# Crossing features 0 to 7 with every later row, and a share of the sums on VectorE, in a factorization tower kernel

## Chip, core and metric

The kernel runs on one core of a Trainium2 chip. The metric is the device time of one execution in microseconds (us). TensorE (PE) multiplies matrices, VectorE (DVE), ScalarE (ACT) and GpSimd (POOL) work on rows of 128 partitions, SyncE (SP) issues loads.

## What is computed

For each of 2048 samples, 32 ids pick 32 embedding rows of 64 values. For each of the 496 pairs i < j a 64 x 64 matrix is put between row i and row j; the 32 plain sums of the rows, the 496 pair values and 16 dense features are the input of a three layer tower.

```python
z = jnp.sum(x, axis=-1)
outer = jnp.einsum('bpd,pde,bpe->bp', x[:, II, :], kernels, x[:, JJ, :])
h = jnp.concatenate([z, outer, dense_ctx], axis=1)
h = jnp.maximum(h @ W_top1 + b_top1, 0.0)
h = jnp.maximum(h @ W_top2 + b_top2, 0.0)
y = h @ W_top3
```

All data are 32 bit floats.

## The kernel before

The batch is cut in 8 chunks of 256 samples (two tiles of 128). Two chunks make a stack, and one tower runs per stack. A row m is the feature pair (2m, 2m + 1), 16 rows in all; a quad is two rows, 8 quads to a chunk.

GpSimd gathers the embedding rows, 8 indirect DMAs per quad (L380). Quads 0 and 1, features 0 to 7, land in `octet`, the others in three slots of `x_rows`. TensorE turns a quad (L405, four transposes into the one bank `ps_x`), ScalarE copies it to `x_sb` (`copy_x`, L618), and VectorE forms its plain sums (`sum_z`, L556) into `extra_sb`.

The pairs are done in two ways:

- A plain unit takes two lefts against a row of rights for all 256 samples. Stage 1 (`stage1`, L440) is four matmuls into one of three PSUM slots `ps_t`. VectorE multiplies by the right rows into `product` (`multiply`, L567; 128x1024 in one instruction, or two of 128x512 where a unit has the row's own pair). Stage 2 (`stage2`, L473) sums over the partitions with a `selector` matrix into `ps_z`, in bursts of three or four units; 16 units fill a tile of `z`, which ScalarE copies (`copy_z`, L631) before the next tile opens.
- A cross unit takes features 0 to 7 against one row for one tile of 128 samples. It is two matmuls (`stage1_cross`, L457) into one of the same PSUM slots, one VectorE product of 128x1024 (`multiply_cross`, L588) into one of three slots of `cross_product`, and 16 sums over 64 values on ScalarE (`sum_cross`, L636, in two halves), each an ACTIVATE that copies and accumulates into one column of `cross_sb`. There is no stage 2.

`CROSS_ROWS` names the rows that meet features 0 to 7 crosswise: eight of them, so 16 cross units and 48 plain units (`NU`) a chunk. Each cross row saves two plain units and costs two cross units. The cross sums of a stack, 128 columns, are turned once (`turn_cross`, L423), as are the dense features and plain sums (`turn_extra`, L415), and both are input tiles of layer 1 beside the three `z` tiles.

`whole_order` (L135) writes one order of events that every engine follows, each taking its own events from it. A user is a unit or a cross unit, and a PSUM slot is reused by the third user after. A burst comes three users (`LAG`) behind its last unit, the halves of a cross sum three and four users behind their cross unit. `cross_at` (L130) puts a cross unit at every third plain unit; in chunk 0 it also waits for its quad, and two may follow each other. Behind each burst one turn of a later quad or, if none is due (`TURN_AT`), one step of a tower is put (`settle`, L165). In chunk 0 the turns stand where `TURN_FIRST` says, quad q right behind the second unit of quad q - 1 for q from 4 on. So a chunk whose predecessor closed a stack (2, 4, 6) carries nearly the whole tower, and the next carries its last two or three steps. The last tower stands at the end (`TAIL`), and one part of its layer 1 ("h1 begin") ahead of the last burst.

SP loads the kernels of the plain units (`k_sb`, 12 blocks of four units) and of the cross units (`kc_sb`, 4 blocks of two rows) in the order of use, behind turns 1 to 5 of chunk 0 (L352 to 357), then the tower's weights.

Of the kernel before, what the change touches and what calls it, by code (L numbers as in the profile page):

```python
# [5 lines left out]
ALU = mybir.AluOpType  # L6
AXIS = mybir.AxisListType
# [4 lines left out]
P = 128  # L12
# [47 lines left out]
XSLOTS = 12  # L60
ZSLOTS = 4

BURST_SIZES = (4, 3, 3, 3, 3)
ZGROUPS = 64
ZFULL = 4 * NU // ZGROUPS
CROSS_BANK, EXTRA_BANK = ZFULL, ZFULL + 1
ZBANKS = ZFULL + 2
ZBURSTS = len(BURST_SIZES)
BURSTS = ZFULL * ZBURSTS
EXTRA = DENSE + FEATURES  # L70

K_ORDER = (*range(ZFULL), EXTRA_BANK, CROSS_BANK)
# [15 lines left out]
AHEAD = 4  # L88


def burst_units(k):

    tile, b = divmod(k, ZBURSTS)
    first = tile * (ZGROUPS // 4) + sum(BURST_SIZES[:b])
    return first, first + BURST_SIZES[b]


def burst_of(v):

    return next(k for k in range(v // (ZGROUPS // 4) * ZBURSTS, CHUNKS * BURSTS) if v < burst_units(k)[1])  # L100


def unit_row(u):
# [127 lines left out]
def program(nc, ids, dense, tables, kg, kc, w1, w2, columns, y):  # L231
    ctx = ExitStack()
    with ctx:
# [92 lines left out]
        @block.sync  # L326
        def _(sp):
            def load_k(b):
                n = KBLOCK * 2 * P
                sp.dma_start(k_sb[:, b * KBLOCK:(b + 1) * KBLOCK, :, :].rearrange("p u h n -> p (u h n)"),  # L330
                             kg[:, b * n:(b + 1) * n]).then_inc(k_loaded[b], 16)

            def load_kc(b):
                n = 2 * OCTET * D
                sp.dma_start(kc_sb[:, 2 * b:2 * b + 2, :].rearrange("p m n -> p (m n)"),
                             kc[:, b * n:(b + 1) * n]).then_inc(kc_loaded[b], 16)

# [12 lines left out]
            sp.dma_start(ids_sb[:, 1:STACKS, :].rearrange("p c n -> p (c n)"),  # L350
                         ids[:, n:STACKS * n]).then_inc(ids_in[1], 16)
            for q in range(1, 6):  # L352
                sp.wait_ge(aux_filled, AUX[("turn", q)] + 1)
                load_k(2 * q)
                load_k(2 * q + 1)
                if q != 2:
                    load_kc(max(0, q - 2))
            sp.dma_start(w1_sb[:], w1.rearrange("(k p) n -> p k n", p=P)).then_inc(weights_in, 16)
            sp.dma_start(w2_sb[:], w2.rearrange("(k p) n -> p k n", p=P)).then_inc(weights_in, 16)
            sp.dma_start(columns_sb[:], columns).then_inc(weights_in, 16)  # L360
            for s in range(STACKS):
                load_dense(s)
# [33 lines left out]
        def _(pe):  # L396
# [17 lines left out]

            def turn_extra(s):  # L415
                pe.wait_ge(dense_in[s % 2], 16 * (s // 2 + 1))
                pe.wait_ge(z_summed, 2 * (s + 1) * QUADS)
                aux_free(("extra", s))
                for t in range(STILES):
                    ins = pe.transpose(ps_x[:, t * P:(t + 1) * P], extra_sb[:, s % 2, t, :], ident[:])  # L420
                ins.then_inc(aux_filled, 1)

            def turn_cross(s):  # L423
                pe.wait_ge(cross_summed, 2 * 2 * CROSS * (s + 1))
                aux_free(("cross turn", s))
                bank = aux_bank(("cross turn", s))
                for t in range(STILES):
# [44 lines left out]

            def stage2(k):  # L473
                first, end = burst_units(k)
                pe.wait_ge(product_ready, end)
                if k % ZBURSTS == 0 and k > 0:
                    pe.wait_ge(z_copied, k // ZBURSTS)
                for v in range(first, end):
                    pair = v % (ZGROUPS // 4)
                    for n in range(4):  # L480
                        ins = pe.matmul(ps_z[32 * n:32 * n + 32, :], selector[:, 30 - 2 * pair:62 - 2 * pair],  # L481
                                        product[:, v % PSLOTS, n, :],
                                        start=(pair == 0), stop=(pair == ZGROUPS // 4 - 1))
# [71 lines left out]
        def _(dve):  # L555
# [44 lines left out]
            dve.wait_ge(selector_set, 1)  # L600
# [4 lines left out]
            for event in ORDER:  # L605
# [3 lines left out]
                    multiply(event[1])  # L609
                elif event[0] == "cross":  # L610
                    multiply_cross(event[1])

        @block.scalar
        def _(act):
# [49 lines left out]
            for event in ORDER:  # L664
# [85 lines left out]
```

## Time and profile before

| | before |
|---|---|
| median of three runs | 847.76 us (847.72 to 849.45) |
| the profiled execution | 847.72 us |
| its span | 846.0 us |
| mean granted clock | 0.992 |
| TensorE busy | 806.3 us (95%) |
| VectorE busy | 634.2 us (75%) |
| ScalarE busy | 561.2 us (66%) |
| GpSimd busy | 484.8 us (57%) |

The span runs from the first to the last recorded instruction. Busy is the time in which an engine had an instruction running, so overlapping instructions count once: a VectorE product lasts 1.21 us, but the next may start before its end. A row of the timeline or the chain gives the start, the length, the engine, the line of the kernel, the operation with its output and input, and how many instructions are merged. A plain matmul of these 32 bit operands counts twice in the matmul counts, once per pass.

### The profile page before, as it was taken

The numbers are of one execution on the slowest core, as the hardware profiler recorded it, in microseconds if no ns is written. First come the engines' busy times: TensorE is split into PE (matmuls) and PEld (weight loads), VectorE is DVE, ScalarE is ACT, GpSimd is POOL, SyncE is SP. The second block draws the span as 40 slices with busy tenths as digits, with TensorE's granted clock in tenths as the row PEclk, the third lists the DMA queues.
The fourth block names the chain that finished last, engine by engine and source line by source line (L and its number), as shares of the span: only waits on it lengthen the run. The fifth ranks groups of instructions, "written<-read, shape, count | busy, mean of one in ns | idle before, by whom it ended". The sixth has DMA issues, their size and how long they took to land.

```text
span 846.0 us, 20852 instructions
## 1 busy us (share of the span) xinstructions
PE 806.3 (95%) x7232; PEld 496.3 (59%) x7232; DVE 634.2 (75%) x644; ACT 561.2 (66%) x4221; POOL 484.8 (57%) x518
## 2 busy tenths in 40 slices
PE   0489999999999999999999999999999999999998
PEld 0346566666665656666665565666666555566653
DVE  0358899999885777799987675799997677779950
ACT  0044997787776666687777665688776765578762
POOL 6777777777777635774777615577477723510000
PEclk9879999999999999999999999999999999999999
DMA  2456111111111100110111100011011100100000
GB/s 82 150 177 193 29 27 28 28 28 28 30 28 28 26 14 19 28 28 20 25 28 28 26 5 21 23 28 28 18 25 28 27 13 14 22 6 2 2 1 0
DMA packets 22553, 28.77 MB, mean 34 GB/s; under 512 B 10784, under 2 KB 11568, under 8 KB 22448
## 3 DMA queue, kind: packets, MB, share of 16 engines
q0 software_dynamic: 16384, 16.81, 8.9%
q1 hardware_dynamic: 6032, 10.62, 3.8%
q8 instruction: 57, 0.93, 0.5%
q14 instruction: 48, 0.39, 0.2%
q10 hardware_dynamic: 32, 0.01, 0.0%
HBM read 27.40 MB, written 0.01 MB: 32 GB/s over the span
## 4 chain that ended last, share of the span: by engine, by line
PE 92%; POOL 4%; issue 2%; ACT 1%; DMA 1%; DVE 0%; POOLq 0%; DVEq 0%
PE ps_t L453 41%; PE ps_z L481 21%; PE ps_t L469 13%; PE ps_x L497 7%; PE ps_x L412 4%; PE ps_x L510 3%; POOL x_rows L380 3%; POOL octet L380 2%; PE ps_t L497 2%; PE ps_t L510 1%; ACT cross_product L646 0%; DMA x_rows<-tbl,ids_sb 0%; PE ps_x L420 0%; DMA ids_sb<-ids 0%; PE ps_x L428 0%
## 5 line engine op out<-in xcount | busy, mean ns | idle before, releaser
L646 ACT ACTIVATE cross_product<-cross_product 128x64 f32<-128x64 f32 x2048 | 490.6, 244 | 23.5 <-DVE cross_product L596 19.7
L380 POOL DMA_INDIRECT x_rows<-tbl,ids_sb x384 | 362.9, 945 | 216.6 <-issue 111.8
L584 DVE TENSOR_TENSOR product<-ps_t,x_sb 128x1024 f32<-128x1024 f32 x320 | 380.1, 1217 | 126.3 <-PE ps_t L453 126.2
L646 ACT ACTIVATION_READ_ACCUMULATOR cross_product<-cross_product 128x1 f32 x2048 | 388.7, 190 | 0.0
L453 PE MATMUL ps_t<-x_sb,k_sb 64*128 64x256 f32 x3072 | 385.0, 388 | 1.3 <-issue 0.7
L453 PEld LDWEIGHTS ps_t<-x_sb,k_sb 64*128 64x128 f32 x3072 | 286.2, 187 | 113.5 <-issue 53.7
L481 PE MATMUL ps_z<-product,selector 128*32 128x256 f32 x3072 | 191.2, 384 | 0.0
L596 DVE TENSOR_TENSOR cross_product<-ps_t,octet 128x1024 f32<-128x1024 f32 x128 | 155.2, 1213 | 6.4 <-PE ps_t L469 4.5
L481 PEld LDWEIGHTS ps_z<-product,selector 128*32 128x32 f32 x3072 | 87.8, 109 | 103.3 <-DVE product L584 29.5
L380 POOL DMA_INDIRECT octet<-tbl,ids_sb x128 | 121.2, 947 | 41.0 <-issue 37.5
L469 PE MATMUL ps_t<-kc_sb,x_sb 64*128 64x512 f32 x512 | 133.9, 602 | 0.0
L625 ACT COPY x_sb<-ps_x 128x512 f32<-128x512 f32 x64 | 37.5, 585 | 110.0 <-PE ps_x L412 110.0
L580 DVE TENSOR_TENSOR product<-ps_t,x_sb 128x512 f32<-128x512 f32 x64 | 43.6, 681 | 19.6 <-PE ps_t L453 19.6
L469 PEld LDWEIGHTS ps_t<-kc_sb,x_sb 64*128 64x128 f32 x512 | 48.9, 189 | 11.8 <-DVE product L584 3.5
L652 ACT ACTIVATE h_sb<-ps_x,columns_sb 128x512 f32<-128x512 f32 x13 | 8.9, 687 | 67.6 <-PE ps_x L497 67.6
L581 DVE TENSOR_TENSOR product<-ps_t,x_sb 128x512 f32<-128x512 f32 x64 | 43.5, 679 | 0.0
L412 PE MATMUL ps_x<-ident,x_rows 128*128 128x128 f32 x192 | 32.0, 290 | 11.3 <-DMA x_rows<-tbl,ids_sb 11.3
L412 PEld LDWEIGHTS ps_x<-ident,x_rows 128*128 128x128 f32 x192 | 20.4, 142 | 30.9 <-issue 18.0
L563 DVE TENSOR_REDUCE extra_sb<-x_rows 128x8 f32<-128x512 f32 x48 | 32.4, 674 | 7.6 <-DMA x_rows<-tbl,ids_sb 7.6
L497 PE MATMUL ps_x<-z_sb,w_sb 128*128 128x512 f32 x78 | 37.1, 610 | 0.0
L412 PE MATMUL ps_x<-ident,octet 128*128 128x128 f32 x64 | 11.4, 304 | 23.9 <-DMA octet<-tbl,ids_sb 23.9
L563 DVE TENSOR_REDUCE extra_sb<-octet 128x8 f32<-128x512 f32 x16 | 10.8, 675 | 21.9 <-DMA octet<-tbl,ids_sb 21.9
(38 smaller groups left out, 155.2 us busy)
## 6 DMA issues: line engine op xcount, KB each, us to landing
k_sb<-kg SPq DMA_DIRECT2D x12, 512.0 KB, 4.6
x_rows<-tbl,ids_sb POOLq DMA_INDIRECT x384
octet<-tbl,ids_sb POOLq DMA_INDIRECT x128, 2.4
kc_sb<-kc SPq DMA_DIRECT2D x4, 512.0 KB, 5.6
w_sb<-w SPq DMA_DIRECT2D x1, 1280.0 KB, 9.6
w_sb<-w SPq DMA_DIRECT2D x1, 512.0 KB, 10.9
y<-y_sb ACTq DMA_DIRECT2D x16, 0.5 KB
ids_sb<-ids SPq DMA_DIRECT2D x1, 192.0 KB, 4.7
```

The lines of the kernel that those rows point to most:

```text
L380: nc.gpsimd.indirect_dma_start(rows[:, t, f * D:(f + 1) * D], None, tables[4 * q + f], bass.IndirectOffsetOnAxis(ap=ids_sb[:, c // 2, n:n ...
L412: ins = pe.transpose(ps_x[:, at:at + P], rows[:, t, 2 * r * D:2 * (r + 1) * D], ident[:])
L453: ins = pe.matmul(ps_t[:, bank + side, h * CHUNK:(h + 1) * CHUNK], k_sb[rows, u, h, :], x_row(c, left // 2)[rows, :], start=True, stop=True)
L469: ins = pe.matmul(ps_t[:, bank + side, :], x_row(c, m)[rows, t * P:(t + 1) * P], kc_sb[rows, at, :], start=True, stop=True)
L481: ins = pe.matmul(ps_z[32 * n:32 * n + 32, :], selector[:, 30 - 2 * pair:62 - 2 * pair], product[:, v % PSLOTS, n, :], start=(pair == 0), ...
L497: ins = pe.matmul(bank, w1_sb[:, k, n * P:(n + 1) * P], z_tile(k, s), start=(k == tiles[0] == K_ORDER[0]), stop=(k == tiles[-1] and tiles ...
L563: dve.tensor_reduce(extra_sb[:, c // 2 % 2, t:t + TILES, at:at + 4], rows.rearrange("p t (f d) -> p t f d", d=D), AXIS.X, ALU.add).then_in ...
L580: dve.tensor_tensor(product[:, v % PSLOTS, 0:2, :], terms[:, 0:2, :], x_sb[:, slot, :, :], ALU.mult)
L581: ins = dve.tensor_tensor(product[:, v % PSLOTS, 2:4, :], terms[:, 2:4, :], right.to_broadcast([P, 2, CHUNK]), ALU.mult)
L584: ins = dve.tensor_tensor(product[:, v % PSLOTS, :, :], terms, right.to_broadcast([P, 4, CHUNK]), ALU.mult)
L596: dve.tensor_tensor(cross_product[:, v % CSLOTS, :, :], ps_t[:, bank:bank + 2, :], right, ALU.mult).then_inc(cross_product_ready, 1)
L646: ins = act.activation(terms, terms, ACT.Copy, accum_out=cross_sb[:, s % 2, c % 2 * TILES + t, at:at + 1])
```

## The change

All twelve rows from 4 on become cross rows, so a chunk has 24 cross units and 40 plain units. Twelve cross rows have 192 sums. `sum_place` puts the sums of the first four cross rows (`SURPLUS`) into 64 columns of `extra_sb` behind the dense features and plain sums, the other 128 into `cross_sb`. The rows of the first weight matrix are laid out to match, and the count of input tiles stays at five.

Of every six cross units the last (`vector_sums`) is summed by VectorE in one `tensor_reduce` of 128x1024 to 16 columns, at the place of the first half of its cross sum in the order; ScalarE sums the other five as before. The new semaphore `cross_reduced` counts the reductions, and those who waited for sums alone now wait for both counts; `turn_extra` waits for the sums that lie in its tile.

The three z tiles are now filled by 16, 16 and 8 units in 16 bursts a chunk of three or two units. Cross units are paced at 5/3 plain units (in chunk 0 too, there also behind the quad's first unit), and the turns are due at earlier units of the now shorter chunk. SP's loop runs to turn 6 and loads two plain blocks fewer and two cross blocks more.

```diff
-CROSS_ROWS = (4, 5, 10, 11, 12, 13, 14, 15)
+CROSS_ROWS = tuple(range(OROWS, ROWS))
+VECTOR_EVERY = 6
...
+SURPLUS = NCROSS - P // (2 * OCTET)
...
-BURST_SIZES = (4, 3, 3, 3, 3)
+BURST_SIZES = ((3, 3, 3, 3, 2, 2), (3, 3, 3, 3, 2, 2), (3, 3, 2))
...
-TURN_AT = {4: 0, 5: 6, 6: 13, 7: 19, 8: 25, 9: 31, 10: 37, 11: 42}
+TURN_AT = {4: 0, 5: 5, 6: 10, 7: 15, 8: 20, 9: 25, 10: 30, 11: 35}
...
+def sum_place(at, half, f):
+
+
+    n = (2 * at + half) * OCTET + f - SURPLUS * 2 * OCTET
+    return (CROSS_BANK, n) if n >= 0 else (EXTRA_BANK, EXTRA + SURPLUS * 2 * OCTET + n)
+
+
+def vector_sums(v):
+
+    return v % VECTOR_EVERY == VECTOR_EVERY - 1
...
 def cross_at(c, n):
 
-    return max(quad_start(CROSS_ROWS[n // TILES] // 2), 3 * n) if c == 0 else 3 * n
+    return max(quad_start(CROSS_ROWS[n // TILES] // 2), 5 * n / 3) if c == 0 else 5 * n / 3
...
-            for q in range(1, 6):
+            for q in range(1, 7):
                 sp.wait_ge(aux_filled, AUX[("turn", q)] + 1)
-                load_k(2 * q)
-                load_k(2 * q + 1)
+                for b in (2 * q, 2 * q + 1):
+                    if b < KBLOCKS:
+                        load_k(b)
                 if q != 2:
                     load_kc(max(0, q - 2))
+            load_kc(CBLOCKS - 1)
...
             def turn_extra(s):
                 pe.wait_ge(dense_in[s % 2], 16 * (s // 2 + 1))
+
+                done = (2 * s + 1) * CROSS + SURPLUS * TILES
+                pe.wait_ge(cross_summed, 2 * (done - vector_count(done)))
+                pe.wait_ge(cross_reduced, vector_count(done))
...
             def turn_cross(s):
-                pe.wait_ge(cross_summed, 2 * 2 * CROSS * (s + 1))
+                done = 2 * CROSS * (s + 1)
+                pe.wait_ge(cross_summed, 2 * (done - vector_count(done)))
+                pe.wait_ge(cross_reduced, vector_count(done))
...
-                if v >= CSLOTS:
-                    dve.wait_ge(cross_summed, 2 * (v - CSLOTS + 1))
+                if v >= CSLOTS and vector_sums(v - CSLOTS):
+                    dve.wait_ge(cross_reduced, vector_count(v - CSLOTS + 1))
+                elif v >= CSLOTS:
+                    dve.wait_ge(cross_summed, 2 * (v - CSLOTS + 1 - vector_count(v - CSLOTS + 1)))
...
+            def reduce_cross(v):
+                c, n = divmod(v, CROSS)
+                at, t = divmod(n, TILES)
+                s = c // 2
+                dve.wait_ge(cross_product_ready, v + 1)
+                if s >= 2 and c % 2 == 0 and n == VECTOR_EVERY - 1:
+                    dve.wait_ge(aux_filled, AUX[("cross turn", s - 2)] + 1)
+                bank, first = sum_place(at, 0, 0)
+                sums = cross_sb if bank == CROSS_BANK else extra_sb
+                dve.tensor_reduce(sums[:, s % 2, c % 2 * TILES + t, first:first + 2 * OCTET],
+                                  cross_product[:, v % CSLOTS, :, :].rearrange("p s (f d) -> p s f d", d=D),
+                                  AXIS.X, ALU.add).then_inc(cross_reduced, 1)
...
+                elif event[0] == "cross sum" and vector_sums(event[1]) and event[2] == 0:
+                    reduce_cross(event[1])
...
-                elif event[0] == "cross sum":
+                elif event[0] == "cross sum" and not vector_sums(event[1]):
                     sum_cross(event[1], event[2])
```

## Rows read from the trace of the kernel before

**Rows 1.** The page: shares of the span in the chain that ended last, by engine.
```profile
PE 92%; POOL 4%; issue 2%; ACT 1%; DMA 1%; DVE 0%; POOLq 0%; DVEq 0%
```

**Rows 2.** Busy time per engine by stretch, from one chunk's first opening burst to the next's.
```profile
core 0: us, PE busy (x) PEld busy (x) DVE busy (x) ACT busy (x) POOL busy (x), PEclk, DMA share, GB/s
141.42:227.84 86.42, 86.42 (x866) 55.99 (x864) 79.02 (x82) 67.53 (x523) 65.39 (x70) 1.00 0.12 28
227.84:337.02 109.18, 109.18 (x922) 65.53 (x920) 79.01 (x82) 71.46 (x530) 67.38 (x72) 1.00 0.11 23
337.02:427.52 90.50, 90.50 (x891) 57.86 (x889) 79.03 (x82) 68.50 (x525) 60.46 (x65) 1.00 0.11 25
```

**Rows 3.** Chain in order of time, a turn and one cycle: start us, us, what.
```profile
99.08 0.59 PE ps_x L412 x4
...
809.12 1.93 PE ps_t L453 x16
811.05 0.86 PE ps_t L469 x4
811.91 0.86 PE ps_t L453 x8
812.77 1.43 PE ps_z L481 x24
```

**Rows 4.** VectorE timeline back to back, then the page's group of the z sums.
```profile
88.77 4.61 DVE L584 TENSOR_TENSOR product<-ps_t,x_sb 128x1024 f32<-128x1024 f32 x4
93.29 0.68 DVE L580 TENSOR_TENSOR product<-ps_t,x_sb 128x512 f32<-128x512 f32 x1
93.89 0.68 DVE L581 TENSOR_TENSOR product<-ps_t,x_sb 128x512 f32<-128x512 f32 x1
94.49 1.21 DVE L584 TENSOR_TENSOR product<-ps_t,x_sb 128x1024 f32<-128x1024 f32 x1
...
L563 DVE TENSOR_REDUCE extra_sb<-x_rows 128x8 f32<-128x512 f32 x48 | 32.4, 674 | 7.6 <-DMA x_rows<-tbl,ids_sb 7.6
```

**Rows 5.** VectorE timeline in chunk 1, instructions behind a burst; brackets: idle before, releaser.
```profile
213.56 2.36 DVE L584 TENSOR_TENSOR product<-ps_t,x_sb 128x1024 f32<-128x1024 f32 x2 [0.46 <-PE ps_t L453]
...
218.64 0.69 DVE L580 TENSOR_TENSOR product<-ps_t,x_sb 128x512 f32<-128x512 f32 x1 [0.46 <-PE ps_t L453]
```

**Rows 6.** ScalarE: sums in the chain, a copy in the timeline, waits (total, times, longest).
```profile
83.70 3.83 ACT cross_product L646 x32
...
401.40 0.59 ACT L625 COPY x_sb<-ps_x 128x512 f32<-128x512 f32 x1 [2.69 <-PE ps_x L412]
401.88 0.26 ACT L646 ACTIVATE cross_product<-cross_product 128x64 f32<-128x64 f32 x1
...
ACT x_sb L625 <- PE ps_x L412: 110.0, 56, 14.1
```

**Rows 7.** TensorE timeline, turns of quads 2 to 5 of chunk 0.
```profile
34.96 0.66 PE L412 MATMUL ps_x<-ident,x_rows 128*128 128x128 f32 x4 [3.02 <-DMA x_rows<-tbl,ids_sb]
...
45.02 1.11 PE L412 MATMUL ps_x<-ident,x_rows 128*128 128x128 f32 x4 [7.54 <-DMA x_rows<-tbl,ids_sb]
...
55.00 0.66 PE L412 MATMUL ps_x<-ident,x_rows 128*128 128x128 f32 x4 [0.79 <-DMA x_rows<-tbl,ids_sb]
...
66.81 0.66 PE L412 MATMUL ps_x<-ident,x_rows 128*128 128x128 f32 x4
```

**Rows 8.** Stretches of 4 us in chunk 0, columns as in rows 2.
```profile
36.00:40.00 4.00, 1.15 (x8) 0.76 (x8) 1.29 (x2) 0.24 (x1) 2.83 (x4) 0.67 0.82 277
...
44.00:48.00 4.00, 2.98 (x10) 1.62 (x12) 0.69 (x1) 0.59 (x1) 3.09 (x4) 0.50 0.28 59
48.00:52.00 4.00, 4.00 (x38) 1.35 (x34) 2.45 (x2) 2.02 (x16) 3.08 (x4) 0.63 0.97 375
```

**Rows 9.** VectorE timeline in chunk 0, a cross product that waits for ScalarE.
```profile
87.63 1.23 DVE L596 TENSOR_TENSOR cross_product<-ps_t,octet 128x1024 f32<-128x1024 f32 x1 [1.88 <-ACT cross_product L646]
```

More of the change, by code:

```diff
@@ L61 @@
 ZSLOTS = 4
-BURST_SIZES = (4, 3, 3, 3, 3)
+BURST_SIZES = ((3, 3, 3, 3, 2, 2), (3, 3, 3, 3, 2, 2), (3, 3, 2))
 ZGROUPS = 64
-ZFULL = 4 * NU // ZGROUPS
+ZFULL = len(BURST_SIZES)
 CROSS_BANK, EXTRA_BANK = ZFULL, ZFULL + 1
 ZBANKS = ZFULL + 2
-ZBURSTS = len(BURST_SIZES)
-BURSTS = ZFULL * ZBURSTS
+BURSTS = sum(len(sizes) for sizes in BURST_SIZES)
 EXTRA = DENSE + FEATURES
@@ L85, with z_place @@
 TOWER = [("extra",), ("cross turn",), ("h1", 0), ("h1", 1), ("h1", 2), ("h1", 3), ("h2", 0), ("h2", 1), ("y",)]
-TURN_AT = {4: 0, 5: 6, 6: 13, 7: 19, 8: 25, 9: 31, 10: 37, 11: 42}
+TURN_AT = {4: 0, 5: 5, 6: 10, 7: 15, 8: 20, 9: 25, 10: 30, 11: 35}
 AHEAD = 4
+def z_place(k):
+    c, b = divmod(k, BURSTS)
+    tile = 0
+    while b >= len(BURST_SIZES[tile]):
+        b -= len(BURST_SIZES[tile])
+        tile += 1
+    return c, tile, b == 0, b == len(BURST_SIZES[tile]) - 1
 def burst_units(k):
-    tile, b = divmod(k, ZBURSTS)
-    first = tile * (ZGROUPS // 4) + sum(BURST_SIZES[:b])
-    return first, first + BURST_SIZES[b]
+    c, b = divmod(k, BURSTS)
+    sizes = [n for tile in BURST_SIZES for n in tile]
+    first = c * NU + sum(sizes[:b])
+    return first, first + sizes[b]
 def burst_of(v):
-    return next(k for k in range(v // (ZGROUPS // 4) * ZBURSTS, CHUNKS * BURSTS) if v < burst_units(k)[1])
+    return next(k for k in range(v // NU * BURSTS, CHUNKS * BURSTS) if v < burst_units(k)[1])
 def unit_row(u):
@@ L283, in program @@
         cross_summed = sem("cross_summed")
+        cross_reduced = sem("cross_reduced")
         sums_done = sem("sums_done")
@@ L474, in stage2 @@
                 first, end = burst_units(k)
+                c, tile, opens, closes = z_place(k)
                 pe.wait_ge(product_ready, end)
-                if k % ZBURSTS == 0 and k > 0:
-                    pe.wait_ge(z_copied, k // ZBURSTS)
+                if opens and k > 0:
+                    pe.wait_ge(z_copied, c * ZFULL + tile)
                 for v in range(first, end):
-                    pair = v % (ZGROUPS // 4)
+                    pair = v % NU % (ZGROUPS // 4)
                     for n in range(4):
@@ L482, in stage2 @@
                                         product[:, v % PSLOTS, n, :],
-                                        start=(pair == 0), stop=(pair == ZGROUPS // 4 - 1))
+                                        start=(pair == 0), stop=(closes and v == end - 1))
                 ins.then_inc(sums_done, 1)
@@ L631, in copy_z @@
             def copy_z(k):
-                c, tile = divmod(k // ZBURSTS, ZFULL)
+                c, tile, _, _ = z_place(k)
                 act.wait_ge(sums_done, k + 1)
@@ L642, in sum_cross @@
                     act.wait_ge(aux_filled, AUX[("cross turn", s - 2)] + 1)
+                if c == 0 and n == 0 and half == 0:
+                    act.wait_ge(extra_zeroed, 1)
                 for f in range(OCTET):
                     terms = cross_product[:, v % CSLOTS, half, f * D:(f + 1) * D]
-                    at = (2 * m + half) * OCTET + f
+                    bank, at = sum_place(m, half, f)
+                    sums = cross_sb if bank == CROSS_BANK else extra_sb
                     ins = act.activation(terms, terms, ACT.Copy,
-                                         accum_out=cross_sb[:, s % 2, c % 2 * TILES + t, at:at + 1])
+                                         accum_out=sums[:, s % 2, c % 2 * TILES + t, at:at + 1])
                 ins.then_inc(cross_summed, 1)
@@ L670, in _ @@
                     copy_turned(event, CROSS_BANK)
-                elif event[0] == "burst" and event[1] % ZBURSTS == ZBURSTS - 1:
+                elif event[0] == "burst" and z_place(event[1])[3]:
                     copy_z(event[1])
-                elif event[0] == "cross sum":
+                elif event[0] == "cross sum" and not vector_sums(event[1]):
                     sum_cross(event[1], event[2])
@@ L720 @@
                 kc[side, :, at, f] = k[n].T
-                w1_rows[CROSS_BANK * P + (2 * at + side) * OCTET + f] = w1[FEATURES + n]
+                bank, at_sum = sum_place(at, side, f)
+                w1_rows[bank * P + at_sum] = w1[FEATURES + n]
     extra = EXTRA_BANK * P
```

2 lines of the change are left out of this document (added).

## Prediction

> **What bounds the kernel now.** Read the chain that ended last first: 92% of the span is TensorE work, 4% is GpSimd, so the end is set by TensorE nearly everywhere [rows 1]. Second, the busy time of every engine by chunk. A stretch from one chunk's first opening burst to the next takes 86.42 us in chunk 1, 109.18 us in chunk 2, which also carries a tower, and 90.50 us in chunk 3, which carries the tower's last steps. TensorE is busy through all of each; VectorE is busy 79.0 us and ScalarE 67.5 to 71.5 us in every one [rows 2]. The reader is to see there that VectorE has 7.4 us of air in chunk 1 and 30 us in chunk 2: a chunk with a tower has room on both other engines, one without has little. Chunks 2, 4 and 6 are the first kind (109.18 each), 1, 3, 5 and 7 the second, and chunk 0 too. The span is 846.0 us, the profiled execution's own time 847.72 us, the median 847.76, so sums against the one hold for the other. The bound for "no change" below is 0.2%, 1.7 us, about what a measurement of this kernel can tell.
>
> **TensorE, per chunk.** The chain in the last chunk repeats: two units of stage 1 behind a burst 1.93 us, a cross unit 0.86, a unit 0.86, a burst of three units 1.43, 5.08 us in all [rows 3]. So a plain unit costs 0.86 + 1.43/3 = 1.34 us, a cross unit 0.86, and the switch behind a burst 1.93 - 2 x 0.86 = 0.21; a turn is 0.59 [rows 3]. Before: 48 x 1.34 + 16 x 0.86 + 15 x 0.21 + 8 x 0.59 = 86.0, against 86.42 measured. The change takes 8 plain units (10.7 us), adds 8 cross units (6.9 us) and one burst (0.21): 3.6 us less per chunk. The tower keeps five input tiles of 128 rows and so its cost. TensorE alone would need 82.8 us in chunk 1 and 105.6 us in chunk 2.
>
> **VectorE, per chunk.** 64 products before and 64 after. Back to back they come every 1.13 us (four from 88.77 to 93.29), a split pair takes 1.20 (93.29 to 94.49), and a z sum goes by the 0.60 of a half product of the same size, for it lasts 674 ns against 0.68 us [rows 4]. 56 x 1.13 + 8 x 1.20 + 8 x 0.60 = 77.7 us. New are 4 reductions of 128x1024. The trace has only 128x512 at 674 ns, as long as a product of that size, so I take a product of double size, 1.13 us back to back; two single reductions, 1.35, is the upper end; a gain is excluded, since it stands in the engine's queue either way. Sum 82.2 us (83.1 at the upper end). The Trainium skill, "VectorE: DVE Perf Modes", section "Rules for kernel authors", speaks against this edit: expect one element a cycle of a reduction on a hot path and restructure instead. By that page's cycle row for an SBUF source my estimate would be (58 + 1024)/0.96 GHz = 1.13 us, and the sum is the same by either; the row shows a reduction no slower than a multiply of its size, but this is an engine with no air left.
>
> **ScalarE, per chunk.** The sums of a cross unit take 3.83 us back to back, 32 instructions [rows 6]. It does 20 of 24 units after, 16 before: +15.3 us on a busy time of 67.5, 82.8 us in chunk 1. A copy of a turned quad occupies it 0.48 us (401.40 to 401.88) and stands in the same queue [rows 6].
>
> So in a chunk without a tower three engines meet at 82.8, 82.2 and 82.8 us. None has slack to hide the others' irregularity, and TensorE's 3.6 us is not won whole. Following the order by hand: between bursts VectorE gains on TensorE and idles about 0.46 us at each burst [rows 5]; after, some 0.3. A reduction puts it 1.13 us behind, and four bursts, just the distance to the next reduction, are needed to make that good. TensorE may run three units ahead (three PSUM slots), so it stalls a few tenths only where two backlogs meet. ScalarE sums five units of 3.83 us that arrive every 3.45 us (82.8/24; 3.2 where no turns stand) and catches up at the sixth; the three slots of cross_product cover about 10 us of lag. I take 1.5 us of stalls per such chunk, between 0 (TensorE alone) and 3.6 (nothing won): 84.3 instead of 86.4, 2.1 us each in chunks 1, 3, 5, 7. Chunks 2, 4, 6: cover of over 20 us, so the whole 3.6 each.
>
> **Chunk 0.** Quads land 10.0 us apart: the waits for gathered rows end at 34.96, 45.02 and 55.00 [rows 7], so quad 5 is there at 65.0. Now TensorE reaches its turn at 66.81, after seven units and two cross units since turn 4. After, only units 7 to 9 and cross unit 4 stand between the two turns, 0.59 + 1.06 + 3 x 0.86 = 4.2 us; even with TensorE late from half speed it comes by 61 and waits some 4 us. From 65.0 to the opening burst of chunk 1 it has 8 turns, 35 units of stage 1, 21 cross units, 34 units in 13 bursts: 4.7 + 30.1 + 18.1 + 16.2 + 2.7 = 71.8, to 136.8. VectorE has 53 products, 8 z sums, 4 reductions and the splits, 69.8 from 66.7, to 136.5. With 2 us of stalls 138.9, against 141.42 now [rows 2]: 2.5 us won. Part of that is a stall of now that goes: two pairs of cross units in close order make VectorE wait 1.88 us for ScalarE's sums [rows 9]; paced by 5/3 they no longer come that close.
>
> **Edits at nothing.** Extra's turn waits for sums of cross units 0 to 7 of a chunk whose later 16 cross units have passed since, over 40 us; SP's loop gains a wait for turn 6, behind which stand two cross kernel blocks and the weights, and the weights are first used in chunk 2. Cross kernel block 1 is now needed for row 6 behind turn 4 (55.00); it is issued at turn 3 (45.02) behind two blocks, 1.5 MB at 375 GB/s [rows 8], 4 us. If a load were late, TensorE would wait for it there, beside the wait for quad 5. The multiply's wait on cross_reduced is for its own engine's earlier work.
>
> **Tail.** The last turn of sums waits for unit 22 on ScalarE. Behind that unit TensorE has about 8.5 us (two units, burst, extra turn, cross unit, 2.8 us of layer 1, burst); the sums end 8.2 to 10.2 us behind it (1.5 until the product, 2.4 to 4.4 of backlog, 3.83, a copy). I charge 1.0.
>
> **Sum.** 2.5 + 4 x 2.1 + 3 x 3.6 - 1.0 = 20.7; 847.7 - 20.7 = 827.0 us.
>
> **The rivals.**
> - TensorE alone sets the end: buffers hide all. Chunk 0 ends at 136.8 (4.6 won), seven chunks win 3.6, no charge at the tail: 29.8, 818 us. For it: the chain of now [rows 1]. Against: 82.8, 82.2, 82.8.
> - The wait for quad 5 lets the clock fall. Around the waits of now the granted clock is 0.67 and then 0.50, the lower level (1.2 GHz), until about 51 us after work began at 45.0 [rows 7, 8]: 6 us at half speed, 3 us lost. The same behind 65.0 gives 830 us. Against: 4 us is shorter than the 7.54 us of idle there, and work at full speed stands before it. The Trainium skill, "TensorE: Matmul & The Clock Gate", Part 1, has the same two levels by recent activity; by that rule the wait may cost this too, and the rows agree that idling lowers the clock.
> - Nothing is won in chunks without a tower: VectorE's backlog behind its four reductions holds them at 86.4, and chunk 0 as it is. Only 10.8 - 1.0 remains: 838 us. For it: the 7.4 us of air on VectorE [rows 2] against 4.5 to 5.4 of reductions in a stretch that is itself 3.6 shorter.
> - Slower: ScalarE's queue. A copy of a turned quad waits for its turn while a finished cross product stands behind it. Now the copies wait 110.0 us over 56 turns, 2 us each, in time that ScalarE has to spare [rows 6]; after, each wait of w us with a product ready adds 8w to its 82.8 (chunks 0, 1), 4w in chunk 7, 8w to 83.8 in chunks 3 and 5. These sum to 36w - 24.2 against now; with -10.8 and +1.0 the kernel becomes slower from w = 0.94. At 1.1 it gives 853 us. Against: a lagging ScalarE comes to the copy late and does not wait.
> - The change not doing what it says would mean that the reductions relieve no one, because ScalarE is not what cross products wait for; that ends as the third rival and is counted there.
>
> **How the numbers follow.** Forecast 0.52 (its own range 821 to 832), clock 0.12, TensorE alone 0.12, nothing won 0.14, slower 0.10. The range reaches to 818 and to 839, which leaves out the slower case and half each of the rivals at 818 and 838 at most. Faster by over 0.2%: 0.52 + 0.12 + 0.12 + 0.11 = 0.87; same 0.03; slower 0.10.
>
> **What would show it.** Chunks with a tower near 105.6 us between opening bursts; those without near 84.3, with VectorE busy over 82; 32 reductions of about 1.2 us; the sums still 3.83 us a unit; a wait of some 4 us for quad 5 ending at 65, clock at 1.00 behind it; a wait of TensorE under 2 us ahead of the last turn of sums. It would be wrong if a cross unit's three slots ran full and the products waited on ScalarE by the microsecond, or if the copies held the sums up as in the fourth rival.

## Result and the profile after

The changed kernel takes 841.78 us, the median of four runs (841.70 to 841.94), against 848.51 us before (now of four runs, 847.72 to 849.45): ratio 0.992, interval 0.9903 to 0.9938. It is faster by 0.8%, where 2.4% was forecast, and lies outside the range. The profiled execution took 841.70 us, its span 840.0 us, 6.0 us less than that of before; the medians differ by 6.7.

First the stretches from one chunk's first opening burst to the next's, which answer [rows 2] (before: 86.42, 109.18 and 90.50); the columns are those of rows 2, and the first line is chunk 0.

```profile
48.06:143.26 95.20, 88.19 (x778) 51.64 (x776) 84.10 (x84) 85.52 (x681) 72.04 (x77) 0.98 0.33 96
143.26:229.53 86.27, 85.27 (x771) 49.79 (x769) 83.19 (x86) 81.88 (x653) 65.19 (x70) 1.00 0.12 28
229.53:336.74 107.21, 106.21 (x827) 60.02 (x825) 83.47 (x86) 86.41 (x663) 66.36 (x71) 1.00 0.10 23
336.74:426.70 89.96, 88.95 (x795) 51.81 (x793) 83.23 (x86) 81.73 (x650) 60.40 (x65) 1.00 0.11 25
```

The second to read is chunk 1: 86.27 us, as long as before. VectorE is busy 83.19 us of it, 79.02 before. Chunks 2, 4 and 6 (107.21 each) win 2.0 us each; chunks 3 and 5 win 0.5 each. Chunk 0 ends at 143.26 instead of 141.42, so it loses 1.8 us. From the opening burst of chunk 7 to the end it is 840.0 - 731.09 = 108.9 us against 846.0 - 736.38 = 109.6, 0.7 us won. The sum is -1.8 + 0.15 + 3 x 2.0 + 2 x 0.5 + 0.7 = 6.0 us, the whole difference of the spans.

What VectorE does in chunk 1 is seen in its timeline (start, length, line, operation; brackets: idle before and releaser):

```profile
157.08 1.22 DVE L625 TENSOR_TENSOR product<-ps_t,x_sb 128x1024 f32<-128x1024 f32 x1
158.21 0.68 DVE L604 TENSOR_REDUCE extra_sb<-x_rows 128x8 f32<-128x512 f32 x1
159.21 1.23 DVE L639 TENSOR_TENSOR cross_product<-ps_t,octet 128x1024 f32<-128x1024 f32 x1 [0.33 <-PE ps_t L509]
160.36 1.22 DVE L625 TENSOR_TENSOR product<-ps_t,x_sb 128x1024 f32<-128x1024 f32 x1
161.49 1.21 DVE L651 TENSOR_REDUCE extra_sb<-cross_product 128x16 f32<-128x1024 f32 x1
162.61 0.68 DVE L621 TENSOR_TENSOR product<-ps_t,x_sb 128x512 f32<-128x512 f32 x1
```

The reduction (L651) takes 1.21 us and its place in the queue 1.12 us (161.49 to 162.61). Every instruction begins where the one before lets it, but for 0.33 us behind a burst. TensorE's timeline shows what stands in that gap, a burst of stage 2, a turn and the next cross unit:

```profile
156.02 1.50 PE L522 MATMUL ps_z<-product,selector 128*32 128x256 f32 x24
157.45 0.66 PE L446 MATMUL ps_x<-ident,x_rows 128*128 128x128 f32 x4
158.04 1.13 PE L509 MATMUL ps_t<-kc_sb,x_sb 64*128 64x512 f32 x4
```

When the burst starts, at 156.02, the work in hand keeps VectorE busy until 158.89; the next unit is ready for it at 159.21. Chunk 1 has eleven such gaps of 0.21 to 0.33 us, 3.1 us in all; the other 83.2 us of 86.3 are work. The opposite wait, of TensorE's weight loads on VectorE's products, grew in the list of waits for chunk 1 (total, times, longest), first before, then after:

```profile
PEld ps_t L453 <- DVE product L584: 3.4, 8, 0.7
```
```profile
PEld ps_t L493 <- DVE product L625: 10.1, 17, 1.4
```

In chunk 0 TensorE's timeline shows the turns, which answer [rows 7]:

```profile
64.89 0.76 PE L446 MATMUL ps_x<-ident,x_rows 128*128 128x128 f32 x4 [4.95 <-DMA x_rows<-tbl,ids_sb]
...
104.79 0.66 PE L446 MATMUL ps_x<-ident,octet 128*128 128x128 f32 x4 [0.80 <-DMA octet<-tbl,ids_sb]
```

and the stretches around the first wait, which answer [rows 8]:

```profile
60.00:64.00 4.00, 0.00 (x0) 0.00 (x0) 2.09 (x2) 4.00 (x35) 3.09 (x4) 1.00 0.59 212
64.00:68.00 4.00, 3.11 (x12) 1.73 (x14) 0.98 (x2) 3.60 (x29) 3.08 (x4) 0.66 0.36 71
68.00:72.00 4.00, 4.00 (x42) 2.25 (x40) 2.51 (x3) 2.10 (x18) 3.09 (x4) 0.91 0.37 122
```

TensorE waits 4.95 us for quad 5, and the granted clock behind it is 0.66 and then 0.91: a mean of the upper level and of the lower one, 0.50 (1.2 GHz). VectorE is busy for 5.6 of these 12 us, so it starves as well.

### The profile page after: what moved, and what is told of

It reads as the page before. It is cut to its first block, busy times and chain, and to the rows that moved or that the text cites. A ratio compares the mean times of both kernels' runs of the same rounds, so it can differ in the third digit from the quotient of the medians.

```text
span 840.0 us, 20410 instructions
## 1 busy us (share of the span) xinstructions
PE 790.4 (94%) x6464; PEld 451.3 (54%) x6464; DVE 668.8 (80%) x676; ACT 675.2 (80%) x5245; POOL 484.1 (58%) x518
## 4 chain that ended last, share of the span: by engine, by line
PE 88%; POOL 6%; issue 3%; DVE 2%; DMA 1%; ACT 0%; POOLq 0%; DVEq 0%
PE ps_t L493 33%; PE ps_t L509 20%; PE ps_z L522 18%; PE ps_x L538 7%; PE ps_x L446 4%; POOL x_rows L414 3%; PE ps_x L551 3%; POOL octet L414 2%; PE ps_t L538 2%; DVE product L625 1%; PE ps_t L551 1%; DVE cross_sb L651 1%; DMA x_rows<-tbl,ids_sb 0%; PE ps_x L458 0%; DMA octet<-tbl,ids_sb 0%
## 5 line engine op out<-in xcount | busy, mean ns | idle before, releaser
L707 ACT ACTIVATE cross_product<-cross_product 128x64 f32<-128x64 f32 x2560 | 612.8, 244 | 11.7 <-DVE cross_product L639 7.5
L707 ACT ACTIVATION_READ_ACCUMULATOR cross_product<-cross_product 128x1 f32 x2560 | 487.5, 190 | 0.0
L414 POOL DMA_INDIRECT x_rows<-tbl,ids_sb x384 | 362.4, 944 | 211.0 <-issue 110.6
L493 PE MATMUL ps_t<-x_sb,k_sb 64*128 64x256 f32 x2560 | 332.2, 390 | 7.7 <-DVE product L625 7.0
L625 DVE TENSOR_TENSOR product<-ps_t,x_sb 128x1024 f32<-128x1024 f32 x256 | 307.2, 1216 | 33.1 <-PE ps_t L493 33.1
L493 PEld LDWEIGHTS ps_t<-x_sb,k_sb 64*128 64x128 f32 x2560 | 239.4, 189 | 138.9 <-DVE product L625 66.6
L639 DVE TENSOR_TENSOR cross_product<-ps_t,octet 128x1024 f32<-128x1024 f32 x192 | 233.7, 1218 | 73.0 <-PE ps_t L509 72.5
L509 PE MATMUL ps_t<-kc_sb,x_sb 64*128 64x512 f32 x768 | 207.1, 617 | 0.3 <-DVE product L625 0.3
L522 PE MATMUL ps_z<-product,selector 128*32 128x256 f32 x2560 | 163.1, 384 | 0.0
L509 PEld LDWEIGHTS ps_t<-kc_sb,x_sb 64*128 64x128 f32 x768 | 67.3, 187 | 35.5 <-issue 22.9
L446 PEld LDWEIGHTS ps_x<-ident,x_rows 128*128 128x128 f32 x192 | 20.7, 143 | 33.7 <-issue 17.9
L651 DVE TENSOR_REDUCE cross_sb<-cross_product 128x16 f32<-128x1024 f32 x24 | 29.0, 1209 | 0.0
```

Of the source, the lines that this page charges most:

```text
L414: nc.gpsimd.indirect_dma_start(rows[:, t, f * D:(f + 1) * D], None, tables[4 * q + f], bass.IndirectOffsetOnAxis(ap=ids_sb[:, c // 2, n:n ...
L446: ins = pe.transpose(ps_x[:, at:at + P], rows[:, t, 2 * r * D:2 * (r + 1) * D], ident[:])
L493: ins = pe.matmul(ps_t[:, bank + side, h * CHUNK:(h + 1) * CHUNK], k_sb[rows, u, h, :], x_row(c, left // 2)[rows, :], start=True, stop=True)
L509: ins = pe.matmul(ps_t[:, bank + side, :], x_row(c, m)[rows, t * P:(t + 1) * P], kc_sb[rows, at, :], start=True, stop=True)
L625: ins = dve.tensor_tensor(product[:, v % PSLOTS, :, :], terms, right.to_broadcast([P, 4, CHUNK]), ALU.mult)
L651: dve.tensor_reduce(sums[:, s % 2, c % 2 * TILES + t, first:first + 2 * OCTET], cross_product[:, v % CSLOTS, :, :].rearrange("p s (f d) -> ...
```

## Experiments

The theory: VectorE's queue bounds every stretch without tower steps, so that four reductions a chunk hand back what TensorE wins, and chunk 0 is held by rows that have not landed. Rivals: TensorE loses the gain itself in switches between plain and cross units; ScalarE's sums and the three slots of cross_product hold the products up. All edits below are to the changed kernel.

**Thin reductions.** The sums of every sixth cross unit then lack 60 of their 64 terms.

```diff
-   cross_product[:, v % CSLOTS, :, :].rearrange("p s (f d) -> p s f d", d=D),
+   cross_product[:, v % CSLOTS, :, :].rearrange("p s (f d) -> p s f d", d=D)[:, :, :, 0:4],
```

> The changed kernel, but each VectorE reduction reads only 4 of the 64 terms of a sum (128x64 in, the same 16 columns out), so it costs about 0.2 us in place of 1.13; the output lacks the other 60 terms of every sixth cross unit, all else is the same. Theory: VectorE bounds every stretch without tower work, and the reductions hand back what TensorE wins. Then chunk 1, 86.27 us from opening burst to opening burst, falls by 2.5 to 3.6 us to 82.7 to 83.8, a chunk with a tower from 107.2 to about 105.6, and the whole from 841.8 to 820 to 828 us. Rival A, TensorE's own switches between plain and cross units eat the gain: the time stays at 841 to 842 us. Rival B, ScalarE and the three slots of cross_product hold the products up: stays at 841 to 842 us as well, since ScalarE's work is the same.

Measured 829.10 us, ratio 0.9774 (0.9759 to 0.9789). A reduction of 128x64 took 209 ns, so 1.0 us less each. Chunk 1 and chunk 2 by stretches:

```profile
141.61:225.06 83.45, 83.45 (x771) 50.49 (x769) 79.47 (x86) 81.45 (x653) 63.03 (x68) 1.00 0.16 28
225.06:331.26 106.20, 106.20 (x826) 60.03 (x824) 79.54 (x86) 87.37 (x671) 69.23 (x74) 1.00 0.14 25
```

Chunk 1 lies where the theory put it, 2.8 us shorter for 3.7 us less of VectorE's busy time (83.19 to 79.47), and both rivals fall: TensorE does the same work in 83.45 us without a gap, and ScalarE has the same 20 units. The chunk with a tower gained 1.0 us, less than the 1.6 expected, and the whole stayed 1 us over the range given; chunk 0 still ended at 141.61.

**Reductions twice.**

```diff
+   dve.tensor_reduce(twice[:], cross_product[:, v % CSLOTS, :, :].rearrange("p s (f d) -> p s f d", d=D),
+                     AXIS.X, ALU.add)
    dve.tensor_reduce(sums[:, s % 2, c % 2 * TILES + t, first:first + 2 * OCTET], ...
```

> The changed kernel with each VectorE reduction made twice, the extra one into a tile that nobody reads: 4 more instructions of 1.13 us back to back a chunk, 4.5 us. Theory (VectorE bounds the stretches without tower work, so there the price is paid in full): chunk 1 from 86.27 to 90.5 to 91, a chunk with a tower from 107.2 to 108.5 to 110, the whole 866 to 873 us. Rival A (TensorE's own switches are the bound and VectorE has some air): chunk 1 below 88.5, the whole below 855 us.

Measured 873.54 us, two runs (872.10 and 874.98), half a microsecond over the range. Chunk 1, 4 us near its start, and chunk 3:

```profile
147.13:239.54 92.41, 87.45 (x771) 50.34 (x769) 87.67 (x90) 82.20 (x651) 69.05 (x74) 0.98 0.15 28
...
148.00:152.00 4.00, 4.00 (x28) 2.00 (x22) 2.15 (x4) 3.11 (x27) 3.09 (x4) 0.62 0.15 26
...
350.36:444.86 94.50, 89.99 (x794) 51.64 (x792) 87.78 (x90) 82.41 (x653) 60.49 (x65) 1.00 0.13 24
```

and the wait of TensorE just ahead of chunk 1:

```profile
146.07 1.13 PE L494 MATMUL ps_t<-x_sb,k_sb 64*128 64x256 f32 x8 [2.13 <-DVE product L626]
```

4.5 us more in VectorE's queue made chunk 1 6.1 us longer, more than the price in full, but chunk 3 4.5 us longer (89.96 to 94.50), just the price. The two differ in the clock. Two reductions in a row made TensorE wait 2.13 us ahead of chunk 1, the granted clock behind that was 0.62 over 4 us, and VectorE stood idle 1.85 us there (until 151.39) for a unit that came late. In chunk 3 the clock was 1.00.

**Four slots of cross_product.**

```diff
-CSLOTS = 3
+CSLOTS = 4
```

> The changed kernel with four slots of cross_product instead of three, so that a product may lie one cross unit (about 3.5 us) longer before ScalarE has summed it. Theory (VectorE's own work is the bound): no change, 841.3 to 842.3 us. Rival B (products wait for ScalarE's sums): faster by 2 us or more, with chunk 1 below 85.5 us.

Measured 841.90 us (841.80 to 842.18), chunk 1 86.26 us. Products do not wait for ScalarE's sums.

**No sums on VectorE.**

```diff
-VECTOR_EVERY = 6
+VECTOR_EVERY = 1 << 20
```

> The changed kernel without any sums on VectorE: ScalarE sums all 24 cross units of a chunk. ScalarE then has 24 x 3.83 + 8 x 0.48 + 3 x 0.3 = 96.7 us a chunk, more than the 86.3 us that chunk 1 takes, and becomes the bound there: chunk 1 takes 96 to 98 us, a chunk with a tower 107 to 109, the tail 4 us more, the whole 880 to 892 us. Rival: if ScalarE had slack beside VectorE's reductions, VectorE's relief would win 2.8 us a chunk as with the thin reductions, about 830 us.

Measured 904.08 us, two runs (901.40 and 906.76). Chunk 1:

```profile
147.14:243.29 96.15, 87.78 (x770) 50.28 (x768) 79.53 (x82) 96.15 (x780) 67.41 (x73) 0.98 0.14 26
```

ScalarE is busy in all of chunk 1, at the 96 us of the sum. The whole is 12 us over the range: a chunk with a tower took 110.6 to 112.5 us where 107 to 109 was expected. That a late ScalarE also copies quads and tower results late would fit, and TensorE waits 3.09 us for one such copy in chunk 2, but this was not tested. So the reductions are needed with 24 cross units; they move the bound from ScalarE to VectorE.

**Turn of quad 5 later** (chunk 0).

```diff
+TURN_FIRST[5] = quad_start(5) - 2
```

> The changed kernel with the turn of quad 5 in chunk 0 placed behind plain unit 11 instead of 9, so that TensorE has two plain units, two cross units and a burst to do before it asks for that quad. Theory: the wait of 4.95 us that ends at 64.89 falls under 1 us, the granted clock stays at 1.00 there, and the opening burst of chunk 1 comes 2 to 4 us sooner than 143.26; VectorE then bounds the rest of chunk 0, so not more. The whole 838 to 840 us. Rival: chunk 0 is set by the gathers that come 10.0 us apart, of which quads 0 to 4 of chunk 1 are waited for too; then the opening burst stays at 143 and the whole at 841 to 842 us.

Measured 843.42 us (841.84 to 844.45; the profiled execution 841.84), ratio 0.9941 (0.9928 to 0.9955). The wait for quad 5 was gone, and the opening burst of chunk 1 stayed at 143.40. The time went to the next waits for rows, 1.67 us for quad 6 and above all quad 1 of chunk 1:

```profile
104.93 0.66 PE L447 MATMUL ps_x<-ident,octet 128*128 128x128 f32 x4 [3.48 <-DMA octet<-tbl,ids_sb]
```

0.80 us became 3.48. The rival was right for this edit alone.

**Turns of chunk 1's quads later.**

```diff
+        late = {8: 28, 9: 30, 10: 33, 11: 38, 12: 3, 13: 8}
-        return (c, u) >= (at, TURN_AT[q]) and not (c == 0 and turned < QUADS)
+        return (c, u) >= (at, late.get(turned, TURN_AT[q])) and not (c == 0 and turned < QUADS)
```

> The changed kernel, with the turns of chunk 1's quads 0 to 5 put later in the order: behind units 28, 30, 33 and 38 of chunk 0 and units 3 and 8 of chunk 1 (20, 25, 30, 35, 0 and 5 now). Theory: chunk 0 is set by the gathers, 10.0 us apart: TensorE asks for quad 1 of chunk 1, which lands at 104.8, with 38.5 us of work still ahead of the opening burst of chunk 1 (27.4 us in the kernel before). With the turns later no wait for rows over 1 us stands behind 65 us, and the opening burst comes 2.5 to 3.5 us sooner, at 139.7 to 140.8 (VectorE's own work ends at about 139.5); the whole 838 to 839.5 us. Rival: VectorE alone sets chunk 0 as it sets chunk 1; then the waits go and the opening burst stays within 1 us of 143.3, the whole 841 to 842 us.

Measured 841.47 us (841.15 to 841.75). No wait for rows stood behind 66 us, and the burst came at 142.88, as the rival said: VectorE's queue, which had starved around the wait for quad 5, had as much left to do.

**Both moves of turns.**

> The changed kernel with both moves of turns at once: quad 5 of chunk 0 behind unit 11, and chunk 1's quads 0 to 5 later. Each alone left the opening burst of chunk 1 at 143.40 and 142.88. Theory: two limits stand one behind the other, the wait for quad 5 (with a clock that falls in it), in which VectorE idles some 5 us, and the wait for quad 1 of chunk 1 at 104.9; with either left, the other's gain is lost. Together VectorE's queue is never empty and the opening burst comes at 138.5 to 140.5; the whole 837.5 to 839.5 us. Rival: VectorE's own work sets chunk 0 whatever the turns do: opening burst at 142.5 to 143.5, the whole 841 to 842 us.

Measured 838.26 us (838.21 to 838.39), ratio 0.9878 (0.9863 to 0.9893). The opening burst of chunk 1 came at 139.24, 4.0 us sooner, where either move alone won less than 0.4. Two limits stood one behind the other: rows that land every 10 us, and VectorE's queue, which loses for good what it idles in the waits for rows. From 48 to 139 us VectorE was busy 83.1 us here, 79.8 in the changed kernel and with the first move, 79.5 with the second. Chunk 1 then took 86.94 us instead of 86.27, so the span fell by 3.4 us.

**Both moves and thin reductions** (60 of 64 terms left out of every sixth cross unit, as above).

> Both moves of turns, and the thin reductions (4 of 64 terms read, the other 60 left out of every sixth cross unit's sums). Theory: with VectorE relieved of 3.7 us a chunk, chunk 0 is left to TensorE and to the gathers: opening burst of chunk 1 at 136.5 to 139, chunk 1 83.4, a chunk with a tower 106.2 as with the thin reductions alone, the whole 823.5 to 827 us against 829.1. This would be what the change is worth with the reductions' cost and the waits for rows taken away. Rival: gathers set chunk 0 in any case: opening burst at 141 or later, the whole 828 us or more.

Measured 828.38 us (827.57 to 829.72), ratio 0.9767. The opening burst came at 136.70, inside the range, but the whole is 1.4 us over its own: chunk 1 took 86.85 us instead of 83.4, with a wait at its quad 7.

```profile
164.75 0.66 PE L448 MATMUL ps_x<-ident,x_rows 128*128 128x128 f32 x4 [2.50 <-DMA x_rows<-tbl,ids_sb]
```

That is the sixteenth quad, at 10 us each: with the reductions and the earlier waits out of the way, TensorE meets the gathers again in chunk 1. Against the thin reductions alone the moves of turns made the span 1.5 us shorter (827.1 to 825.6): chunk 0 gave 4.9, chunk 1 took 3.4 back.

**Ten cross rows, no sums on VectorE.**

```diff
-CROSS_ROWS = tuple(range(OROWS, ROWS))
+CROSS_ROWS = (4, 5, *range(8, ROWS))
-VECTOR_EVERY = 6
+VECTOR_EVERY = 1 << 20
-BURST_SIZES = ((3, 3, 3, 3, 2, 2), (3, 3, 3, 3, 2, 2), (3, 3, 2))
+BURST_SIZES = ((4, 3, 3, 3, 3), (4, 3, 3, 3, 3), (3, 3, 3, 3))
-TURN_AT = {4: 0, 5: 5, 6: 10, 7: 15, 8: 20, 9: 25, 10: 30, 11: 35}
+TURN_AT = {4: 0, 5: 5, 6: 12, 7: 17, 8: 23, 9: 28, 10: 34, 11: 38}
-    return max(quad_start(CROSS_ROWS[n // TILES] // 2), 5 * n / 3) if c == 0 else 5 * n / 3
+    return max(quad_start(CROSS_ROWS[n // TILES] // 2), 2.2 * n) if c == 0 else 2.2 * n
...
```

Left out here are SP's loop, which ends a turn earlier, and the two waits for `cross_reduced`, which go.

> A version in between: ten cross rows (4, 5 and 8 to 15), 20 cross and 44 plain units a chunk, one cross unit per 2.2 plain ones, 14 bursts, no sums on VectorE. ScalarE sums 20 units a chunk, as many as in the changed kernel. Theory: VectorE has 64 products and 8 plain sums, 77.7 us, and is no bound; ScalarE 81.4; TensorE saves 4 units' worth, 1.9 us, and one switch: chunk 1 takes 84.3 to 84.8 us, a chunk with a tower 107.1 to 107.5, the whole 831 to 834 us, faster than both kernels. Rival A (a cross unit costs TensorE more than 0.86 us through switches): 839 us or more. Rival B (20 units on ScalarE are too many): about 841 us.

Measured 843.44 us (841.33 to 843.79), ratio 0.9934 (0.9921 to 0.9948): a miss by 9 us. The middle was near what was expected: chunk 1 84.98, chunks 2 and 3 104.11 and 92.68, 2.9 us under the pair of before; a step of the tower of 3.7 us moved from chunk 2 to chunk 3. What was forgotten were the ends. Chunk 0 closed at 143.52, and the chain of the tail shows ScalarE (start us, us, what):

```profile
806.34 7.65 ACT cross_product L705 x64
```

Two cross units' sums stand in the path ahead of the last turn; in the changed kernel VectorE sums the last one, and TensorE did not wait there.

**Ten rows, VectorE sums the last cross unit of a chunk, and turns 8 to 11 later.** Beside the edits of the ten rows; `late` is used as above.

```diff
+VECTOR_EVERY = CROSS
+        late = {8: 28, 9: 33, 10: 36, 11: 41}
```

> The version with ten cross rows, with two additions: VectorE sums the last cross unit of each chunk (one reduction of 128x1024 a chunk), and chunk 0 turns quads 0 to 3 of chunk 1 behind units 28, 33, 36 and 41. Without them its last turn of sums stood behind 7.65 us of sums on ScalarE and its chunk 0 ended 2.1 us later than in the kernel before. Theory: ScalarE is done with its last unit in time, so the tail shrinks by 3.5 to 4 us; chunk 0 by 2 to 3; VectorE has 1.1 us more in a chunk of 85.0 and holds nothing up. The whole 836 to 838.5 us, the fastest so far that computes everything. Rival: a reduction on VectorE costs its own 1.13 us in every chunk as in the changed kernel, and chunk 0 is not set by the gathers: then 841 us or more.

Measured 843.72 us (843.49 to 845.30; the profiled execution 845.30). Both repairs worked: chunk 0 closed at 140.26, and from the last burst to the end it was 843.3 - 815.9 = 27.4 us instead of 31.4. But TensorE waited 2.10 us for quad 4 of chunk 1, still in chunk 0, and 2.81 us for quad 5 (until 145.00), with a granted clock of 0.60 from 144 to 148, and chunk 1 took 90.02 us; one reduction per chunk cost 0.76 us in chunk 2 (104.87 against 104.11) and as much in chunk 3, where VectorE is idle for 25 and 13 us. VectorE's timeline in chunk 2, and TensorE's:

```profile
327.64 1.21 DVE L642 TENSOR_TENSOR cross_product<-ps_t,octet 128x1024 f32<-128x1024 f32 x1
328.77 1.21 DVE L654 TENSOR_REDUCE cross_sb<-cross_product 128x16 f32<-128x1024 f32 x1
329.90 1.21 DVE L628 TENSOR_TENSOR product<-ps_t,x_sb 128x1024 f32<-128x1024 f32 x1
331.03 0.68 DVE L607 TENSOR_REDUCE extra_sb<-x_rows 128x8 f32<-128x512 f32 x1
331.62 1.21 DVE L628 TENSOR_TENSOR product<-ps_t,x_sb 128x1024 f32<-128x1024 f32 x1
```
```profile
332.89 2.33 PE L496 MATMUL ps_t<-x_sb,k_sb 64*128 64x256 f32 x16 [0.37 <-DVE product L628]
```

The reduction stands between products in an unbroken queue, and TensorE, three units ahead, waits for the product behind it. Idle time elsewhere in the chunk doesn't help.

**Ten rows, the kernel's last cross unit alone on VectorE, turns 8 to 15 later.**

```diff
+VECTOR_EVERY = CHUNKS * CROSS
+        late = {8: 28, 9: 33, 10: 36, 11: 41, 12: 3, 13: 8, 14: 13, 15: 18}
```

> The version with ten cross rows, VectorE summing one cross unit alone, the very last of the kernel, and the turns of chunk 1's quads 0 to 7 put later (behind units 28, 33, 36 and 41 of chunk 0 and 3, 8, 13 and 18 of chunk 1). Before, the same with a reduction in every chunk and the first four turns later ended chunk 0 at 140.26 and had its tail at 27.4 us, but chunk 1 waited for quads 4 and 5 (2.1 and 2.8 us), and every chunk with a reduction took 0.75 us more than without. Theory: gathers 10.0 us apart set the start, and the reduction costs where it stands since three PSUM slots don't cover it. Opening burst of chunk 1 at 139.5 to 141, chunk 1 in 85 to 86, the later chunks as with ten rows (104.1 and 92.7), tail 27.4: 835.5 to 837.5 us. Rival: the later turns hold up plain units or z sums further on; then chunk 1 stays over 88 and the whole over 839 us.

Measured 834.65 us (834.19 to 834.87), ratio 0.9834 (0.9821 to 0.9847): the fastest of those that compute all, 7 us under the changed kernel, 13 under the one before, and 3.6 under the changed kernel with both moves of turns. Chunks 0, 1, 2 and 3:

```profile
49.00:137.25 88.25, 86.44 (x827) 53.88 (x825) 79.47 (x81) 83.30 (x668) 66.78 (x71) 1.00 0.35 99
137.25:222.81 85.56, 85.56 (x823) 53.69 (x821) 79.52 (x83) 83.66 (x668) 64.67 (x69) 1.00 0.15 28
222.81:327.64 104.83, 104.17 (x867) 61.38 (x865) 79.01 (x82) 83.58 (x647) 70.80 (x76) 1.00 0.14 25
327.64:420.31 92.67, 92.67 (x850) 56.56 (x848) 78.93 (x82) 84.32 (x668) 58.59 (x63) 1.00 0.13 24
```

Chunk 0 closed sooner than expected (139.5 to 141), with the clock at 1.00 in all of it.

## Why the prediction was wrong

The direction was right, the size not: 20.7 us forecast, 6.0 measured between the two profiled executions. By its own steps:

- **TensorE, per chunk.** The term was a little too large: 3.6 us a chunk were forecast, and with thin reductions each kind of chunk saves 3.0 (86.42 to 83.45, 109.18 to 106.20, 90.50 to 87.51). One count was wrong the other way. The three z tiles have 6, 6 and 3 bursts, 15 a chunk as before, not 16 as said ahead of the prediction, so by its own prices the sum should have been 3.8. And it shared out a burst evenly, 1.43/3 = 0.48 us a unit, though a burst of two takes 1.00 us (the thin run):

```profile
165.25 1.07 PE L522 MATMUL ps_z<-product,selector 128*32 128x256 f32 x16
166.25 0.66 PE L446 MATMUL ps_x<-ident,x_rows 128*128 128x128 f32 x4
```

  So a unit less in a burst saves 0.43 us. Eight units less in as many bursts save 3.4, and stage 1 saves nothing, with eight plain units less and eight cross units more at the same 0.86.
- **VectorE, per chunk.** The price of a reduction was right (1.12 us in the queue; 1209 ns long), and the sum of 82.2 near: VectorE is busy 83.2 us in chunk 1, where the last instruction ahead of each gap counts with its whole length. The Trainium skill, "VectorE: DVE Perf Modes", section "Rules for kernel authors", advises to expect one element a cycle of a reduction and to restructure. The runs agree: 1209 ns for 1024 elements and 209 ns for 64 in the thin run are 1.04 ns an element, one cycle at the 0.96 GHz that the prediction used. The warning was worth more than the weight it got.
- **Stalls in a chunk without a tower: the step that failed first.** Between 0 and 3.6 us I took 1.5; chunk 1 shows 3.5 over the 82.8. The prediction saw that VectorE would still idle some 0.3 us at a burst, but never added that to VectorE's own sum. Its queue runs dry behind eleven of the fifteen bursts even though it is the bound, since the work in hand is shorter than a burst and the next unit: 83.2 + 3.1 = 86.3. I had put the engines' sums side by side as if the larger were the time, and guessed the rest. The thin reductions give 2.8 us of it back. That the gaps come from the bursts is read from the timeline; no run changed the bursts or the number of PSUM slots alone. Won in chunks 1, 3, 5: 0.15, 0.5, 0.5 instead of 2.1 each, the outcome of the third rival; 5.1 us of the miss.
- **Chunks with a tower: the cover was not where the reductions are.** 3.6 each was forecast because VectorE is idle over 20 us in them; 2.0 was won, 4.9 us of the miss. The idle time lies behind the tower's steps, and the reductions stand elsewhere, as in chunk 2 of the changed kernel:

```profile
265.38 1.22 DVE L639 TENSOR_TENSOR cross_product<-ps_t,octet 128x1024 f32<-128x1024 f32 x1 [4.79 <-PE ps_t L509]
...
273.20 1.21 DVE L625 TENSOR_TENSOR product<-ps_t,x_sb 128x1024 f32<-128x1024 f32 x1
274.33 1.21 DVE L651 TENSOR_REDUCE cross_sb<-cross_product 128x16 f32<-128x1024 f32 x1
275.45 1.21 DVE L625 TENSOR_TENSOR product<-ps_t,x_sb 128x1024 f32<-128x1024 f32 x1
```

  The thin ones give back 1.0 us there, and a single one costs 0.76. The other 0.6 is TensorE's own, as above.
- **Chunk 0.** The wait of 4 us for quad 5 came as said (4.95). I followed the gathers only that far. TensorE asked for quad 1 of chunk 1 at 104, with 38.5 us of work (143.26 - 104.79) still to do, where before the opening burst of chunk 1 came 27.4 us behind that turn. And I charged the wait to TensorE alone, while VectorE, the bound of what follows, starved in it. +2.5 was forecast, -1.8 measured, 4.3 us of the miss; moving the turns gives 4.0 back.
- **The clock rival** was real but small: granted 0.66 and 0.91 for 8 us, 0.34 x 4 + 0.09 x 4 = 1.7 us at most. The Trainium skill, "TensorE: Matmul & The Clock Gate", Part 1, ties the level to recent activity. The trace agrees, with 0.66 behind an idle stretch of 4.95 us. Moving quad 5's turn alone took the wait and the lower clock away and won nothing, so the loss hid behind the gathers.
- **ScalarE** did as forecast: 81.9 us busy in chunk 1 where 82.8 was said, four slots change nothing, and the slower rival, copies that hold up the sums, did not come. No charge was due at the tail either; there and in chunk 7 0.7 us was won where 1.1 was forecast.

What stays open: about half a microsecond a chunk. With thin reductions the 64 units of stage 1 in chunk 1 take 59.5 us from start to start, before 58.9. A plain, a cross and a plain unit in a row start at 144.00, 144.86 and 145.72 there, 0.86 us apart, so changing between the kinds costs nothing by itself. TensorE's weight loads wait for VectorE's products more often there (13 times, 8 before), which would fit VectorE's other work; no run tells it apart.

## What to carry to other kernels

When a change moves three engines to within a few per cent of each other, the time is not the largest of the sums: add, per hand-over, what the buffer between them does not cover, and test it by making the suspected instruction thin rather than by taking it out. An engine's idle time covers new work only where it lies; a chunk's mean says nothing about the spot in the queue. Retune the start and the end with the middle: with fewer rows crossed and the turns set to when rows land, a smaller version of the same idea won 13 us, the changed kernel with its turns set likewise 9.6. The kernel before with its turns set likewise was not tried, so how much of either gain the turns alone would bring is not shown.

## What the runs showed of the hardware beyond that

A VectorE reduction of 128x1024 to 16 columns lasts 1209 ns and takes 1.12 us of its queue; one of 128x64 to 16 columns lasts 209 ns. So the length is nearly all in the elements, 1.04 ns each. With the reductions made twice, 4.5 us of instructions cost 4.5 us in chunk 3, and 6.1 in chunk 1, where the clock fell.

The length of TensorE's wait does not tell by itself whether the granted clock falls. Behind the wait of 4.95 us in the changed kernel it was 0.66 over 4 us, behind the 2.13 us with the reductions made twice 0.62, and from 1 us before the end of the 2.81 us with ten rows and one reduction a chunk 0.60. Behind the 3.48 us with quad 5's turn later it stayed at 1.00.
